# A recommender tower: set-up reordered, and the next tile's lookups moved behind the fourth octet's wide matmuls

## The edit

In the set-up:

- The ids of tile 0 are loaded by themselves, ahead of those of tiles 1 to 15, and the bias b1 has its own semaphore, so that VectorE's first step no longer waits for it.
- GpSimd's eight weight sums (four in each step) go to VectorE, so GpSimd goes from the gathers of tile 0 right to those of tile 1.
- The one-hot columns get their own buffer, and those of tile 1 are made between the two `less_part` steps instead of after the weight sums. The lookups of tile 1 run before tile 0's octets instead of after them.
- The products of W2 by W1 rotate through six PSUM banks instead of seven.
- The lookup ids lie in DRAM as tile x field x row, so that a tile's 6 x 128 ids are one contiguous piece for each partition.

In every tile but the last, `lookup(t + 1)` stands behind the fourth octet's matmuls.

```diff
-        one_hot = early_w[0:LR, 0:LCH * P // 2].bitcast(BF16).rearrange("p (c b) -> p c b", b=P)
+        one_hot = sb("one_hot", [LR, LCH, P], BF16)
...
-        V1_BANKS = 7
+        V1_BANKS = 6
...
-                sp.dma_start(ids_sb[u][:], ids_lookup[:, bass.ds(P * t, P)].unsqueeze(0).broadcast_to([P, NL, P])
+                sp.dma_start(ids_sb[u][:], ids_lookup[bass.ds(t, 1)].broadcast_to([P, NL, P])
...
             gather(0, 0, every=True)
-
-            v1_complete(pool)
-            pool.wait_ge(s_add, 1)
-            sum_weights(pool, PARTS_POOL, 0).then_inc(s_addp, 1)
-            pool.wait_ge(s_addp, 1)
-            sum_weights(pool, PARTS_POOL, 1).then_inc(s_addp, 1)
+            pool.wait_ge(s_idsrest, 16)
             for t in range(1, TILES):
                 gather(t, t % 2)
...
-            pe.wait_ge(s_w1load, 32)
+            pe.wait_ge(s_b1load, 16)
...
                 top2(t - 1, 1 - u)
+                rows0_sums(g, u, t, (3,))
+                rows1_sums(g, u, t, (3,))
                 if not last:
                     lookup(t + 1)
-                rows0_sums(g, u, t, (3,))
-                rows1_sums(g, u, t, (3,))
                 top3(t - 1, 1 - u)
                 z_sums(t, u)
 
+            pe.wait_ge(s_cast, 6)
+            lookup(1, first=True)
             for o in range(OCT):
                 rows0_sums(0, 0, 0, (o,))
                 rows1_sums(0, 0, 0, (o,))
-            pe.wait_ge(s_cast, 6)
-            lookup(1, first=True)
             weight_transposes()
...
-            act.dma_start(idx_all[:], ids.rearrange("(t p) f -> p t f", p=P)).then_inc(s_ids, 16)
-            act.dma_start(w1s[:, V1W - 1:V1W], b1).then_inc(s_w1load, 16)
+            tile_ids = ids.rearrange("(t p) f -> p t f", p=P)
+            act.dma_start(idx_all[:, 0], tile_ids[:, 0]).then_inc(s_ids, 16)
+            act.dma_start(w1s[:, V1W - 1:V1W], b1).then_inc(s_b1load, 16)
+            act.dma_start(idx_all[:, 1:TILES], tile_ids[:, 1:TILES]).then_inc(s_idsrest, 16)
...
                     round_parts(j // 4 - 1)
+                if j == 6:
+                    act.activation(row_bank, rows_sb[:], ACT.Copy).then_inc(s_rows, 1)
...
-            dve.wait_ge(s_w1load, 32)
+            dve.wait_ge(s_w1load, 16)
...
-            for n in range(PARTS - 1):
-                less_part(n)
+            less_part(0)
+            dve.wait_ge(s_rows, 1)
+            lookup_columns(0, 1, first=True)
+            less_part(1)
             group_operands(0, 0, 0)
             group_operands(0, 0, 1)
             set_ones(1)
             v1_complete(dve)
-            dve.wait_ge(s_add, 1)
-            EARLY = 8
+            dve.memset(T[GRAM_END:XYR, S_G, COLS[0]], 0.0)
+            EARLY = 4
             sum_runs(PARTS_DVE[:EARLY], 0)
             group_operands(0, 0, 2, first=True)
+            sum_weights(dve, PARTS_XY, 0)
             sum_runs(PARTS_DVE[EARLY:], 0).then_inc(s_add, 1)
             dve.wait_ge(s_add, 2)
+            sum_weights(dve, PARTS_XY, 1)
             sum_runs(PARTS_DVE, 1).then_inc(s_add, 1)
...
-            dve.wait_ge(s_rows, 1)
-            lookup_columns(0, 1, first=True)
             tile_operands(0, 1, first=True)
```

More of the change, by code:

```diff
@@ L237, in dlrm_program @@
         w1s = sb("w1_sym", [P, V1W])
[L240 to L243, removed]
-        one_hot = early_w[0:LR, 0:LCH * P // 2].bitcast(BF16).rearrange("p (c b) -> p c b", b=P)
+        w1_sb = GS[:].rearrange("p x b -> p (x b)")[:, 0:F * F].rearrange("p (m l) -> p m l", l=F)
+        w2_sb = T[:, 0:F, 0:P]
+        one_hot = sb("one_hot", [LR, LCH, P], BF16)
         scale_sb = sb("scale", [P, NS])
@@ L276, in dlrm_program @@
         s_ids = sem("ids_loaded")
+        s_idsrest = sem("ids_after_tile0_loaded")
         s_w1load = sem("w1_loaded")
+        s_b1load = sem("b1_loaded")
         s_w2load = [sem(f"w2_loaded{n}") for n in range(len(W2_PARTS))]
@@ L293, in dlrm_program @@
         s_add = sem("weight_sums_step")
-        s_addp = sem("weight_sums_gpsimd_step")
         s_vt = sem("weights_transposed")
@@ L401, in dlrm_program @@
         HALF_XY = (X + Y) // 2
-        PARTS_POOL = [(S_XYC - h * XH, -h * XYR, h * XH, (h + 1) * XH, seg) for h in range(2) for seg in SEG_XY]
-        PARTS_POOL += [(S_1 + 1 - 2 * XH, -SPARE, 2 * XH, X, (0, X, HALF_XY, Y, F)),
+        PARTS_XY = [(S_XYC - h * XH, -h * XYR, h * XH, (h + 1) * XH, seg) for h in range(2) for seg in SEG_XY]
+        PARTS_XY += [(S_1 + 1 - 2 * XH, -SPARE, 2 * XH, X, (0, X, HALF_XY, Y, F)),
                        (S_1 + 1 + SPARED - 2 * XH, SPLIT - SPARE, 2 * XH, X, (SPLIT, HALF_XY, Y, Y, F))]
@@ L549, in weight_transposes @@
                 pe.wait_ge(s_add, 4)
-                pe.wait_ge(s_addp, 2)
                 pe.wait_ge(s_cload, 16 * 4)
@@ L714, in _ @@
                     round_parts(j // 4 - 1)
+                if j == 6:
+                    act.activation(row_bank, rows_sb[:], ACT.Copy).then_inc(s_rows, 1)
             act.wait_ge(s_cast, 6)
             act.memzero(BD[1][:]).then_inc(s_zero, 1)
-            act.wait_ge(s_v1c[0], len(V1_ACT))
-            act.wait_ge(s_v1c[1], len(V1_DVE))
-            act.activation(row_bank, rows_sb[:], ACT.Copy).then_inc(s_rows, 1)
             To = T[:].rearrange("p j (u q o b) -> p u o j q b", u=2, q=Q4, o=OCT)
@@ L819, in _ @@
             act.wait_ge(s_add, 4)
-            act.wait_ge(s_addp, 2)
             act.wait_ge(s_cload, 16 * 4)
@@ L933, in _ @@
             dve.memset(ones_sb[:], 1.0)
-            dve.memset(T[GRAM_END:XYR, S_G, COLS[0]], 0.0)
             w1v = w1s[:].unsqueeze(1)
             turned = w1_sb[:].rearrange("p m l -> p l m")
-            dve.wait_ge(s_w1load, 32)
+            dve.wait_ge(s_w1load, 16)
             for l0, l1 in GROUPS:
@@ L989, in _ @@
             dve.wait_ge(s_add, 4)
-            dve.wait_ge(s_addp, 2)
             dve.memset(Q[1][:, :, C_ONE], 1.0)
-            dve.wait_ge(s_rows, 1)
-            lookup_columns(0, 1, first=True)
             tile_operands(0, 1, first=True)
@@ L1018 @@
         given("ids", inputs["ids"]),
-        given("ids_lookup", np.asarray(inputs["ids"]).T[list(LOOKUP)]),
+        given("ids_lookup", np.asarray(inputs["ids"]).T[list(LOOKUP)].reshape(NL, TILES, P).transpose(1, 0, 2)),
         given("row_number", row_numbers(np)),
```

## What the kernel has to compute

```python
e = jnp.stack([tbl_f[ids[:, f]] for f in range(26)], axis=1)     # 2048 x 26 x 32
x1 = einsum('bik,bjk,hij->bhk', e, e, W1) + b1                   # H1 = 128
x2 = einsum('bik,bjk,hij->bhk', x1, e, W2) + b2                  # H2 = 128
z = concatenate([x1, x2], axis=1).sum(-1)                        # 2048 x 256
h = concatenate([z, dense_ctx], axis=1)                          # 2048 x 272
h = maximum(h @ W_top1 + b_top1, 0)                              # 512
h = maximum(h @ W_top2 + b_top2, 0)                              # 256
y = h @ W_top3
```

## Where the time went without the edit

| | |
|---|---|
| median of three runs | 501.28 us |
| the profiled execution | 503.81 us, its span 502.0 us |
| TensorE matmuls busy | 449.6 us (90%) |
| VectorE busy | 332.4 us (66%) |
| ScalarE busy | 318.7 us (63%) |
| GpSimd busy | 326.3 us (65%), 321.0 us of it in 326 gathers |
| chain that ended last | TensorE 78%, GpSimd 11%, DMA 4%, issue 4% |
| share of slices 1 to 8 (12.55 us each) in which TensorE is busy, in tenths | 1 9 6 0 9 7 9 3 |

### Its profile

One profiled execution on the slowest core, in us unless ns is written; L12 is line 12 of the kernel. 1 busy time (PEld: TensorE's weight loads), 2 busy tenths in 40 slices (PEclk: granted clock), 3 DMA queues, 4 the chain that ended last, 5 costly groups with the idle time before them and its releaser, 6 DMA issues.

```text
span 502.0 us, 11894 instructions
## 1 busy us (share of the span) xinstructions
PE 449.6 (90%) x4604; PEld 429.3 (86%) x4604; DVE 332.4 (66%) x488; ACT 318.7 (63%) x849; POOL 326.3 (65%) x338
## 2 busy tenths in 40 slices
PE   1960979399999999999999999999999999999996
PEld 0420978399999999999999999999999999999995
DVE  4539980949687786959494949494949586776100
ACT  3594348366667675757585757676676666675752
POOL 3778877777777777777777777777676767600000
PEclk9995599789999999999999999999999999999999
DMA  7571015111215121213171211312112211100000
GB/s 209 108 150 27 9 21 41 14 14 29 40 24 43 23 44 19 46 18 44 18 36 26 35 29 30 34 32 33 27 36 27 37 24 39 18 1 8 1 9 1
DMA packets 33863, 17.86 MB, mean 36 GB/s; under 512 B 11473, under 2 KB 33199, under 8 KB 33711
## 3 DMA queue, kind: packets, MB, share of 16 engines
q1 hardware_dynamic: 21198, 11.97, 15.1%
q0 software_dynamic: 10432, 5.36, 7.0%
q10 hardware_dynamic: 2208, 0.21, 0.4%
HBM read 15.71 MB, written 0.01 MB: 31 GB/s over the span
## 4 chain that ended last, share of the span: by engine, by line
PE 78%; POOL 11%; DMA 4%; issue 4%; ACT 2%; DVE 1%; POOLq 0%; ACTq 0%
PE bank L584 22%; PE bank L617 22%; PE bank L570 14%; POOL embedding_sb L515 10%; PE bank L598 7%; PE bank L642 6%; PE bank L632 3%; PE bank L633 3%; DMA embedding_sb<-tbl,idx_all_sb 2%; ACT sums_sb L749 2%; DMA idx_all_sb<-ids 1%; PE bank L634 1%; DVE shared_sb L905 1%; POOL sums_sb L356 1%; POOL sums_sb L360 0%
## 5 line engine op out<-in xcount | busy, mean ns | idle before, releaser
L515 POOL DMA_INDIRECT embedding_sb<-tbl,idx_all_sb x326 | 321.0, 985 | 110.2 <-issue 97.7
L617 PEld LDWEIGHTS bank<-sums_sb,shared_sb 128*128 128x128 f32 x1024 | 115.5, 192 | 10.0 <-issue 10.0
L617 PE MATMUL bank<-sums_sb,shared_sb 128*128 128x128 f32 x1024 | 118.1, 276 | 6.0 <-ACT sums_sb L749 6.0
L858 DVE TENSOR_TENSOR early_weights_sb<-lookup_ids_sb,bank 125x2048 bf16<-125x2048 int32 (+1 forms) x30 | 115.2, 3879 | 0.0
L749 ACT ACTIVATE sums_sb<-bank 128x432 f32<-128x432 f32 x128 | 67.9, 530 | 60.6 <-PE bank L584 60.1
L917 DVE TENSOR_SCALAR top_activations_sb<-top_activations_sb,w_top_sb 128x128 f32<-128x128 f32 x16 | 5.2, 326 | 127.3 <-ACT top_activations_sb L782 127.3
L584 PE MATMUL bank<-blockdiag_sb,products_sb 128*128 128x108 f32 x512 | 67.9, 288 | 0.0
L584 PE MATMUL bank<-blockdiag_sb,shared_sb 128*128 128x108 f32 x512 | 66.2, 284 | 0.0
L731 ACT ACTIVATE gram_sb<-bank 16x320 f32<-16x320 f32 x64 | 27.4, 428 | 59.5 <-PE bank L570 57.5
L584 PEld LDWEIGHTS bank<-blockdiag_sb,products_sb 128*128 128x128 f32 x512 | 63.1, 201 | 0.0
L584 PEld LDWEIGHTS bank<-blockdiag_sb,shared_sb 128*128 128x128 f32 x512 | 61.4, 196 | 0.0
(11 more groups left out here) (63 smaller groups left out, 504.1 us busy)
## 6 DMA issues: line engine op xcount, KB each, us to landing
lookup_ids_sb<-ids_lookup SPq DMA_DIRECT2D x15, 384.0 KB
embedding_sb<-tbl,idx_all_sb POOLq DMA_INDIRECT x326
early_weights_sb<-w2t SPq DMA_DIRECT2D x1, 1152.0 KB, 7.5
w_top_sb<-w_top_in SPq DMA_DIRECT2D x2, 512.0 KB
sums_sb<-gram_sb SPq DMA_DIRECT2D x64, 16.0 KB
blockdiag_sb<-tbl SPq DMA_DIRECT2D x4, 156.2 KB
sums_sb<-gram_sb SPq DMA_DIRECT2D x32, 8.0 KB
early_weights_sb<-w2t SPq DMA_DIRECT2D x1, 384.0 KB, 5.0
```

The source lines that it names most:

```text
L515: pool.indirect_dma_start(out=E[u][:, f * K:(f + 1) * K], out_offset=None, in_=tables[f], in_offset=bass.IndirectOffsetOnAxis(ap=idx_all[: ...
L617: mm = pe.matmul(z, V[rows, s, :], T[rows, s, COLS[u]], start=n in (0, Z2_SLABS), stop=n in (Z2_SLABS - 1, NS - 1))
L858: dve.tensor_tensor(one_hot[:, c:c + m * n, :].rearrange("p (f c) b -> p f c b", f=m), ids_sb[u][0:LR, i:i + m, :].unsqueeze(2).broadcast_ ...
```

## Forecast, written ahead of the run

TensorE was taken to bound the kernel from 97.27 us on, waiting for the set-up before that. From 501.3 us, 12 us for the set-up and 5.6 us for the loop came off: about 483.5 us, range 477 to 489.

## On the chip

New time over old: 0.971, so faster.

The kernel after takes 485.66 us (median of four runs, 484.88 to 489.66) where the kernel before takes 501.38: a ratio of 0.971, 95% interval 0.9653 to 0.9766, so 15.7 us less. The forecast was 483.5 us in a range of 477 to 489.

What follows compares the result with a forecast made beforehand.

Steps and rivals of the forecast that it cites:

- The term for the loop: Each of fourteen tiles: moved lookups hide the folded sums' 0.40 us wait for ScalarE's copy of the last wide sums, 5.6 us.
- nothing waits in return: Each tile: VectorE reads the lookups only at 304.69 us, and in the new place they end near 302.9 us.
- The term for the set-up: Set-up before tile 1: earlier gathers for its second field group and faster landing, less slowed gathers, make 12 us.
- The early ids of tile 0: Set-up, gathers: tile 0's wait of 7.55 us for all ids shrinks by an estimated 4 us.
- The faster landing with contiguous lookup ids: Set-up, gather at 75.40 us, 11.79 us to land beside ids in small pieces: contiguous ids give back an estimated 6 us.
- the other branch: Set-up, tile 0: without columns and lookups ahead of the transposes, folded sums end near 79 us; tile 1 starts near 85.
- VectorE's earlier first step: Start of set-up: without its wait for the bias it starts some 4 us earlier, paying for half of the columns.
- The way to a slower kernel: Set-up: columns and moved sums push weight sums to 77 us, slowing gathers; tile 1 at 106, about 505 us; slower 0.02.

## Looking back

### Why the prediction held in its total and missed in two of its terms

**The main cause of the 15.7 us.** Two parts of the change made most of them. First, the lookups behind the fourth octet fill the time in which TensorE waited for ScalarE's last copy: with this alone the kernel before went from 501.12 to 494.15 us, 7.0 us less. Second, GpSimd goes from tile 0's gathers right to those of tile 1, as its weight sums are on VectorE: with these sums back on GpSimd the kernel after took 491.88 us instead of 485.66, 6.2 us more, and VectorE stood idle 8.88 us for gathers again. A third part, the one-hot columns and lookups of tile 1 taken out of the space between weight sums and transposes, gives about 3 us: with them put back the kernel took 488.82 us, and its trace starts tile 1 2.9 us later, but the intervals of the two times overlap. The first part was made alone and the other two were undone alone, so they need not add up exactly. The contiguous lookup ids have a share in the set-up's part too (below), which no run measured alone; nor did any undo the six PSUM banks.

**The term for the loop: mechanism right, size too small.** The forecast took the wait of 0.40 us ahead of each tile's folded sums (the 64 matmuls by the folded weights), times 14 tiles, 5.6 us. Measured were 0.47 us for each tile (26.31 to 25.84), 6.6 us in the trace and 7.0 us in the medians. The wait had also broken the pipelining: unbroken, the folded sums start 0.07 us before the modelled end of the matmul in front. That nothing waits in return was right: VectorE reads the lookups behind its own products, as before.

**The term for the set-up: 12 us forecast, 8.5 us measured (494.15 - 485.66), along another path.** The forecast let the gathers of tile 1's second field group, on which the set-up waited, come 12 us earlier. The gathers came off the path as forecast: the second group of tile 1 was there when VectorE came for it at 72.36 us, against 87.21 us before. Two estimates in it need a note. The early ids of tile 0 were to bring 4 us; with the ids of all tiles in one load the first gather starts only 1.8 us later and the kernel takes 484.20 us, no more than with early ids. The faster landing with contiguous lookup ids was estimated at 6 us; with GpSimd's sums put back, the gather that ended the wait landed after 2.47 us beside such a load, where the kernel before needed 11.79 us, so this term was too small. In the kernel after the gathers around tile 1 land in 2.3 to 4.6 us, and the sixteenth and last one that the second group needs is issued at 67.42 us, ahead of that load (73.15 us), so the term does not act on this group there.

The step that failed is the other branch, which was only to allow the 12 us. The forecast let tile 0's folded sums end ten microseconds earlier, near 79 us, because the one-hot columns and lookups would leave the space ahead of the transposes and the columns would find half their room in VectorE's earlier first step. VectorE's first step did start 5.8 us earlier (4.19 against 9.96 us), and it paid for nothing: VectorE's next step needs the first of ScalarE's three roundings of the lookup tables to bf16, which waited for loads until 22.78 us (19.24 before). With the ids in one load the bias came late again and TensorE's weight products started at 11.61 us instead of 5.46, and the kernel took no longer (484.20 us). The columns then stood for 7.67 us ahead of a step of VectorE that the third rounding needs, and this began at 37.27 us instead of 28.34. All that hangs on it, the copies of the weight products, the zeroing of the block diagonal and the first octet of tile 0, came later than before the change (55.22 against 51.22 us). The folded sums ended at 84.84 us, 4.2 us earlier and not ten, and ScalarE's fills of the block diagonal set the start of tile 1 at 87.10 us. With the columns one step further back the third rounding starts at 31.66 us and tile 1 at 85.24 us, near the forecast start of 85; the time of 484.44 us is not clearly another.

That the total came within 2.2 us is luck in part. The loop gave 1.4 us more than its term (7.0 against 5.6) and the set-up 3.5 us less (8.5 against 12). And inside the set-up VectorE took up tile 1's second group 14.9 us earlier, more than the 12 forecast, while ScalarE let tile 1 start only 10.2 us earlier in the trace.

**A base that didn't match.** The durations of the set-up came from an execution of 503.81 us, the sum was taken from the median of 501.28 (and gives 483.7, not 483.5). With the lookups alone moved, and so the old set-up, tile 1 starts at 96.06 us instead of 97.27. So part of the trace's 10.2 us may belong to that one execution; how much of the 3.5 us that the term missed comes from this is not shown.

**The way to a slower kernel** was that the longer weight sums slow the gathers down. They do: beside VectorE's sums, which read both operands from SBUF, one gather took 7.51 us and two others over 3 us, while beside the one-hot columns, which read one operand from PSUM, six gathers kept their 0.94 to 0.95 us. The page "SBUF — State Buffer" of the Trainium skill (section "SBUF: two separate sides") describes an exclusive lock on a port pair between a GpSimd operation that reads SBUF and a VectorE operation with two SBUF inputs. The trace agrees in direction (7.51 us against 0.94), though some gathers beside the sums took only 1.0 us. But tile 1's gathers had started at 39.60 us instead of 48.28, and thirteen of the sixteen that the second group needs had been made when the 7.51 us began.

### What to carry to other kernels

When a set-up has several chains of nearly the same length, undo the parts of a change one by one: here the removal of 5 us of work from the engine that issues the gathers was worth 6.2 us, the early load of their indices nothing. Before work is moved into a gap, look at what waits behind that gap: the columns fit VectorE's spare time and still held up ScalarE by 5.6 us, and through it TensorE. In a loop bound by one engine, independent work of that engine belongs between the producer of a value and the matmuls that need another engine's copy of it.

### What the hardware showed that was not expected

- A stop of TensorE costs more than its length. After 2.26 us without matmuls the next stretch of tile 1 ran 5.70 us at a mean granted clock of 0.70, after 6.8 us (with the weight sums back on GpSimd) it ran 7.4 us at 0.51. Two other traces with long stops agree: 7.1 us without matmuls, then 7.7 us at 0.50; 8.2 us, then 7.1 us at 0.55. And, with the one-hot columns one step further back, an octet stage that began 4.3 us earlier after an idle wait of 9.04 us lost more than half of it again, with 11.25 us at 0.50.
- W2 in pieces of 512 bytes landed after 9.5 to 10.2 us in six traces, in larger pieces after 7.4 and 7.5 us in two, at the same size of 1152 KB and among other loads.
- A gather on GpSimd beside a load of 384 KB of lookup ids landed after 2.47 us where the ids came as one piece for each partition, and after 10.46 and 11.79 us where they came in pieces of 512 bytes. The kernels differ in other things too.
- In one run TensorE took 537 ns on the mean for matmuls of 276 ns, and was busy 1134.7 us instead of 449.6, though the records show a granted clock of 1.000. Other engines kept their times. The cause is open.
